# Attention steps of a decoder layer in new orders: cross softmax one step later, projection in the step of its row

## The edit

Each engine's `body` gets a new order. The lags stay the same, but some work of a unit moves to another step: the projection is done in the step of its row (`xT` in place of `proj` on TensorE), the output projection `project` and its copy one step later (`q` in place of `out`), cross maxima, soften, exponentials and turns one step later (`pv_x` in place of `q`), the cross eviction and normalise one step later (`on_x`, `st_x`). The first half of the cross weighed sums goes ahead of the cross scores, the second half behind them. What step 33 no longer does is written out behind it. The diff, cut to the new orders (what is left out are the same lines at their old places and the bodies of blocks that only move):

GpSimd:

```diff
             def body(t, u, live):
-                if live("q"):
...
-                    nc.gpsimd.tensor_scalar(xn["s"][:], x_all[:, u["q"], :], mv[i][:, 0, 0:1], None,
...
-                if t == 1:
                     pool.wait_ge(sem("px_rs"), px_turn(t))
                     pool.wait_ge(sem("px_mean"), px_turn(t))
+                if live("norm"):
                     normed("p", t, u["norm"], xn["p"][:], "p_xT")
                 if live("proj"):
...
                         hmask_sb[:, 0:HG].unsqueeze(1).unsqueeze(3).broadcast_to([P, NB, HG, S]), ALU.mult).then_inc(sem("s_khd"), 1)
+                if live("st_x"):
+                    normed("x", t, u["st_x"], h_all[:, u["st_x"], :], None)
+                if live("xb"):
...
+                    nc.gpsimd.tensor_tensor(x_all[:, u["xb"], :], x_all[:, u["xb"], :], obias[:], ALU.add).then_inc(sem("p_xb"), 1)
                 if live("on_x"):
                     pool.wait_ge(sem("x_on"), at(u["on_x"]))
...
+                    nc.gpsimd.tensor_scalar(xn["s"][:], x_all[:, u["q"], :], mv[i][:, 0, 0:1], None,
+                                            ALU.subtract).then_inc(sem("s_xn"), 1)
...
```

TensorE:

```diff
-            def cross_weighed(u):
-
-                pe.wait_ge(sem(f"l_vx{u % RING}"), V_UNIT * (u // RING + 1))
-                weigh("x", u, 0, vx[:, u % RING, :])
-                weigh("x", u, 1, vx[:, u % RING, :])
+            def cross_weighed(u, halves=(0, 1)):
+
+                if 0 in halves:
+                    pe.wait_ge(sem(f"l_vx{u % RING}"), V_UNIT * (u // RING + 1))
+                for g in halves:
+                    weigh("x", u, g, vx[:, u % RING, :])
...
             def body(t, u, live):
+                if live("soft_s"):
+                    turn("s", u["soft_s"], 0)
+                    turn("s", u["soft_s"], 1)
+                if live("q"):
+                    project(u["q"])
+                if live("on_x"):
+                    turn_back("x", u["on_x"])
+                if live("xT"):
...
+                    nc.tensor.transpose(ps_xT, xn["p"][:], id_sb[:]).then_inc(sem("p_xT"), 1)
+                if live("soft_s"):
+                    pe.wait_ge(sem("p_v"), at(u["soft_s"]))
+                    weigh("s", u["soft_s"], 0, v_s[u["soft_s"] % 2][:])
+                    weigh("s", u["soft_s"], 1, v_s[u["soft_s"] % 2][:])
+                if t == 1:
+                    keep_clock(3, bank[3])
+                if live("S_s"):
+                    pe.wait_ge(sem("s_khd"), at(u["S_s"]))
+                    scores("s", u["S_s"], pT, k_s)
+                if live("pv_x"):
+                    turn("x", u["pv_x"], 0)
+                    turn("x", u["pv_x"], 1)
+                if live("soft_s"):
+                    turn_back("s", u["soft_s"])
                 if t == LAG["q"]:
                     keep_clock(2, bank[3])
                 if live("q"):
                     query(u["q"])
-                if live("proj"):
-                    pe.wait_ge(sem("p_xnT"), at(u["proj"]))
+                if live("xT"):
+                    pe.wait_ge(sem("p_xnT"), at(u["xT"]))
...
                 if t in (1, 2, 3):
                     keep_clock(1 if t == 1 else 4, bank[3])
+                if live("pv_x"):
+                    cross_weighed(u["pv_x"], (0,))
                 if live("q"):
                     cross_scores(u["q"])
                 if live("pv_x"):
+                    cross_weighed(u["pv_x"], (1,))
                 if live("out"):
                     turn_output(u["out"])
...
             phase_a(body, last=LAST_FULL)
+
+            pe.wait_ge(sem("s_prT"), G * U)
+            turn_rows(0)
+            project(U - 2)
+            turn_back("x", U - 4)
+            turn("x", U - 3, 0)
+            turn("x", U - 3, 1)
```

ScalarE, behind the copies pT and v_s of the projection:

```diff
                 if live("soft_s"):
+                    exp("s", u["soft_s"], 0)
+                    exp("s", u["soft_s"], 1)
+                if live("on_x"):
+                    evicted("x", u["on_x"])
+                if live("q"):
+                    output(u["q"])
+                if live("soft_s"):
                     turned("s", u["soft_s"], 0)
                     turned("s", u["soft_s"], 1)
                 bulk_of_step(t)
...
                     nc.scalar.copy(xnT[:], ps_xT).then_inc(sem("p_xnT"), 1)
+                if live("pv_x"):
+                    exp("x", u["pv_x"], 0)
...
                     nc.scalar.copy(kx_second, zero[:, 0:1].broadcast_to([P, CHUNK * NB * HG * S])).then_inc(sem("kx_zero1"), 1)
+                if live("pv_x"):
+                    exp("x", u["pv_x"], 1)
+                if live("soft_s"):
+                    evicted("s", u["soft_s"])
+                if live("pv_x"):
+                    turned("x", u["pv_x"], 0)
+                    turned("x", u["pv_x"], 1)
                 if live("q"):
+                    query(u["q"])
```

VectorE:

```diff
                     moments("p", u["norm"])
+                if live("st_x"):
+                    normalise("x", u["st_x"])
+                if live("norm"):
+                    mean_variance("p", t, u["norm"])
+                if live("pv_x"):
+                    mean_variance("s", u["pv_x"] + LAG["q"], u["pv_x"])
+                if live("soft_s"):
+                    maxima("s", u["soft_s"])
+                if live("st_x"):
+                    dve.wait_ge(sem("x_x"), at(u["st_x"]))
+                    moments("x", u["st_x"])
                 if live("out"):
                     invert("s", u["out"])
+                if live("st_x"):
+                    mean_variance("x", t, u["st_x"])
+                if live("soft_s"):
+                    soften("s", u["soft_s"], 0)
+                    soften("s", u["soft_s"], 1)
+                if live("out"):
                     normalise("s", u["out"])
+                if live("pv_x"):
+                    maxima("x", u["pv_x"])
+                if live("pv_x"):
+                    soften_both("x", u["pv_x"])
                 if live("q"):
...
                     nc.vector.tensor_tensor(x_all[:, u["q"], :], ps_wo, x_all[:, u["q"], :], ALU.add).then_inc(sem("s_x"), 1)
+                if live("on_x"):
+                    invert("x", u["on_x"])
                 if live("q"):
                     dve.wait_ge(sem("s_x"), at(u["q"]))
                     moments("s", u["q"])
...
+            mean_variance("s", U + 1, U - 3)
+            normalise("x", U - 5)
+            maxima("x", U - 3)
+            soften_both("x", U - 3)
             moments_x(U - 5)
```

More of the change, by code:

```diff
@@ L469, in body @@
                     nc.gpsimd.tensor_tensor(rs[i][:, 1:3], ve[:, 1:3], mhalf[:], ALU.pow).then_inc(sem("px_rs"), 1)
-                if t == 1:
+                if live("norm") or live("st_x"):
                     pool.wait_ge(sem("px_rs"), px_turn(t))
                     pool.wait_ge(sem("px_mean"), px_turn(t))
+                if live("norm"):
                     normed("p", t, u["norm"], xn["p"][:], "p_xT")
@@ L480, in body @@
                         hmask_sb[:, 0:HG].unsqueeze(1).unsqueeze(3).broadcast_to([P, NB, HG, S]), ALU.mult).then_inc(sem("s_khd"), 1)
[L481 to L485, removed]
+                if live("st_x"):
+                    normed("x", t, u["st_x"], h_all[:, u["st_x"], :], None)
+                if live("xb"):
+                    if u["xb"] == 0:
+                        pool.wait_ge(sem("obias"), 1)
+                    pool.wait_ge(sem("p_xn"), at(u["xb"]))
+                    nc.gpsimd.tensor_tensor(x_all[:, u["xb"], :], x_all[:, u["xb"], :], obias[:], ALU.add).then_inc(sem("p_xb"), 1)
                 if live("on_x"):
@@ L748, in body @@
                     keep_clock(1 if t == 1 else 4, bank[3])
-                if live("on_x"):
-                    turn_back("x", u["on_x"])
+                if live("pv_x"):
+                    cross_weighed(u["pv_x"], (0,))
                 if live("q"):
                     cross_scores(u["q"])
-                if live("soft_s"):
-                    turn("s", u["soft_s"], 0)
-                    turn("s", u["soft_s"], 1)
                 if live("pv_x"):
[L757 to L761, removed]
-                if live("xT"):
-                    pe.wait_ge(sem("p_xn"), at(u["xT"]))
-                    if u["xT"] >= 1:
-                        pe.wait_ge(sem("p_v"), u["xT"])
-                        pe.wait_ge(sem("p_pT"), u["xT"])
-                    nc.tensor.transpose(ps_xT, xn["p"][:], id_sb[:]).then_inc(sem("p_xT"), 1)
+                    cross_weighed(u["pv_x"], (1,))
                 if live("out"):
                     turn_output(u["out"])
-                if t == FIRST_HT:
-                    pe.wait_ge(sem("s_prT"), G * U)
-                    turn_rows(0)
-                if live("soft_s"):
-                    turn_back("s", u["soft_s"])
-                if live("out"):
-                    project(u["out"])
-                if t == 1:
-                    keep_clock(3, bank[3])
-                if live("S_s"):
```

(30 more changed lines are left out.)

59 lines of the change are left out of this document (21 added, 38 removed).

## The program it belongs to

```python
x = x + _L0_attn_ref(_layernorm(x), Wv, bv, Wo, bo)     # q = k = v = one projection, 16 heads of 8, softmax, output projection
x = x + _L0_xattn_ref(_layernorm(x), ctx_1024, ctx_1024)  # keys and values are the context itself, 16 heads, no projection
x = x + _L0_ffn_ref(_layernorm(x), ...)                  # a shared SwiGLU and one of 7 experts per token
```

## The kernel as it stood

| | us |
|---|---|
| median of 3 runs | 435.97 |
| profiled execution | 433.87 |
| its span | 431.9 |
| TensorE matmul busy | 414.1 (96%) |
| VectorE busy | 318.9 (74%) |
| ScalarE busy | 300.6 (70%) |
| GpSimd busy | 281.3 (65%) |

### Profiler output for the unedited kernel

The page is one execution under the profiler, slowest core; times in us unless marked ns, Lnnn a source line. Parts: engine busy times, 40 slices in busy tenths (PEclk is TensorE's granted clock), DMA queues, the critical chain, the costliest instruction groups (busy, mean ns, idle before and its releaser), DMA issues.

```text
span 431.9 us, 16168 instructions
## 1 busy us (share of the span) xinstructions
PE 414.1 (96%) x5545; PEld 307.5 (71%) x5546; DVE 318.9 (74%) x790; ACT 300.6 (70%) x683; POOL 281.3 (65%) x471
## 2 busy tenths in 40 slices
PE   8899999999999999999999999899999899999996
PEld 5545655655556555555565666689999899999995
DVE  7568999999999899999999998585434444444444
ACT  7858888888888788888888986532223466666641
POOL 8556868868778688687887855247777464444441
PEclk9999999999999999999999999999999999999999
DMA  5253434534445445454443449942223355530001
GB/s 104 46 85 46 62 66 54 79 51 54 89 64 73 91 65 93 75 70 75 47 61 43 46 61 183 289 96 84 85 87 93 92 135 144 141 96 26 28 31 51
DMA packets 180195, 35.21 MB, mean 82 GB/s; under 512 B 145491, under 2 KB 177622, under 8 KB 180128
## 3 DMA queue, kind: packets, MB, share of 16 engines
q1 hardware_dynamic: 170096, 24.54, 35.7%
q0 software_dynamic: 2816, 6.10, 4.1%
q10 hardware_dynamic: 7216, 3.69, 3.1%
HBM read 20.86 MB, written 15.67 MB: 85 GB/s over the span
## 4 chain that ended last, share of the span: by engine, by line
PE 74%; DMA 8%; SPq 5%; issue 4%; ACT 3%; DVE 3%; POOL 2%; POOLq 0%; DVEq 0%; ACTq 0%
PE psum L816 20%; PE psum L628 11%; PE psum L619 11%; PE psum L875 10%; PE psum L640 7%; SPq L195 5%; DMA attention_out<-on_s 5%; PE psum L650 4%; PE psum L734 2%; DMA orow<-attention_out 2%; PE psum L722 2%; ACT oT_s L974 1%; PE psum L695 1%; PE psum L741 1%; PE psum L911 1%
## 5 line engine op out<-in xcount | busy, mean ns | idle before, releaser
L1386 DVE TENSOR_TENSOR gT<-gT,psum 128x384 f32<-128x384 f32 x66 | 36.5, 554 | 69.6 <-ACT gT L1107 40.5
L1107 ACT ACTIVATE gT<-psum 128x384 f32<-128x384 f32 x70 | 34.0, 487 | 46.8 <-PE psum L816 39.0
L580 POOL DMA_INDIRECT out<-yrow,token x38 | 37.0, 973 | 40.0 <-DVE yrow L1519 35.3
L478 POOL TENSOR_TENSOR k_s<-pT,hmask_sb 128x1024 f32<-128x1024 f32 x32 | 60.9, 1903 | 1.4 <-ACT pT L1023 1.4
L875 PE MATMUL psum<-wdn_sb,gT 128*128 (+1 forms) x420 | 58.3, 275 | 0.0
L816 PE MATMUL psum<-fhT,wtile 128*128 128x128 f32 x456 | 57.1, 275 | 0.0
L816 PEld LDWEIGHTS psum<-fhT,wtile 128*128 128x128 f32 x456 | 53.9, 192 | 0.0
L875 PEld LDWEIGHTS psum<-wdn_sb,gT 128*128 128x128 f32 x420 | 52.5, 192 | 0.6 <-issue 0.4
L444 POOL TENSOR_SCALAR xn_s<-rows_all,mv 128x128 f32<-128x128 f32 x30 | 18.3, 609 | 50.2 <-DVE mv L1194 40.6
L816 PE MATMUL psum<-hT_all,wup_sb 128*128 128x128 f32 x384 | 48.4, 276 | 1.4 <-ACT gT L1107 1.4
L968 ACT COPY prT_x<-psum 128x512 f32<-128x512 f32 x62 | 33.4, 589 | 21.0 <-PE psum L628 20.8
(11 more groups left out here) (183 smaller groups left out, 873.3 us busy)
## 6 DMA issues: line engine op xcount, KB each, us to landing
ring<-sorted_rows SPq DMA_DIRECT2D x30, 130.0 KB
sorted_rows<-nowhere_row SPq DMA_DIRECT2D x38, 65.0 KB, 2.3
wup_sb<-in_wup SPq DMA_DIRECT2D x7, 352.0 KB, 10.4
ring<-in_ctxv SPq DMA_DIRECT2D x64, 32.0 KB, 3.4
attention_out<-on_s SPq DMA_DIRECT2D x62, 32.0 KB, 2.7
orow<-attention_out SPq DMA_DIRECT2D x31, 64.0 KB
sorted_rows<-nowhere_row SPq DMA_DIRECT2D x3, 650.0 KB, 9.6
cross_keys<-in_ctxk ACTq DMA_DIRECT2D x14, 128.0 KB, 3.1
```

Source lines behind the costliest of these rows:

```text
L478: nc.gpsimd.tensor_tensor(k_s[:], pT[:].rearrange("p (b k) -> p b k", b=NB).unsqueeze(2).broadcast_to([P, NB, HG, S]), hmask_sb[:, 0:HG].u ...
L580: pool.indirect_dma_start(out=out, out_offset=bass.IndirectOffsetOnAxis(ap=token[p][:, 0:1], axis=0), in_=yrow[p][:, :], in_offset=None, b ...
L1386: nc.vector.tensor_tensor(g, g, ps_up[p][:, 0:CH * P], ALU.mult).then_inc(sem("f_g"), 1)
```

## Expected

TensorE's full queue was taken as the bound, VectorE close behind. 21 steps -13.0, eight SyncE steps -3.0, start +1.9, end +5.2: together -8.9 us, from a median of 435.97 to 427 us; range 420 to 436.

## On the chip

Faster: a run takes 1.6% less time than it did.

| | kernel before | changed kernel |
|---|---|---|
| median of 10 runs each, same chip | 435.62 us | 428.72 us (425.10 to 430.16) |
| ratio, with 95% interval | | 0.9835 [0.9805, 0.9866] |
| once more on another chip, 7 and 4 runs | 436.92 us | 430.38 us, ratio 0.9859 [0.9789, 0.9929] |
| profiled execution, span | 433.87, 431.9 us | 430.11, 427.9 us |

What follows compares the result with a forecast made beforehand.

Steps and rivals of the forecast that it cites:

- the twelve steps: From turn s of step 15 to that of step 27; by the forecast's prices eight at 7.5 us, four at 7.2.
- The step: TensorE's reordered queue: start-to-start times sum to 6.89, with shape changes 7.2 us a step (ends 6.9 and 7.55).
- The cut of weigh x: TensorE, weigh x split around scores x: seven shape changes a step for eight, so the cut is paid for elsewhere.
- The tightest loop: Scores x, maxima, soften, residual, xn_s, query, back to scores x: 7.06 us against TensorE's 7.2, margin 0.14.
- Rival 2: GpSimd's xn_s comes late by 0.6 us in each step: a step of 7.8, time 440 us, slower; chance 0.12.
- SyncE's eight steps: SyncE's queue, cycles from 118.11 to 181.12 us: 59.9 us for eight, 7.5 a step (ends 7.2 and 7.9).
- Rival 1: SyncE holds more than its eight steps: the 15 steps 9 to 23 stay at 7.75, time 433 us; chance 0.15.
- The start: Up to turn s(2): ScalarE's clearing delays the first rows; turn s(2) at 30.4 for 28.52, +1.9 us (ends 0.5, 3.3).
- the clearing: ScalarE clears half of the key ring in step 2, 3.62 us, now ahead of the oT_s copy; turn_back s(0) near 19.4.
- The end: Last turn s to last projection: scores x(29) 4.5 us after that turn instead of 1.02 before, +5.2 (ends 4.5 and 6).
- The good ends of the range: Step 6.95, eight at 7.3, start +0.5, end +5 together: -16.8 us and 419; low end put at 420.

Runs made afterwards that it cites:

- the second profile: Changed kernel unchanged, profiled again with the second set of runs, on another chip: profiled execution 430.11 us, span 427.9; median 430.38 us, ratio 0.9859.
- the memset: Changed kernel with a memset of 512 columns added on GpSimd in each step right ahead of xn_s: a regular step took 7.34 us, against 7.00.
- the joined writes: Changed kernel with the two prefill writes of a step issued as one of twice the size: steps 15 to 27 87.19 us, time 424.30 us, ratio 0.9726.

## Looking back

### Why the prediction came out as it did

The terms of the sum, against the spans of the second profile:

| term | forecast | measured |
|---|---|---|
| start, to turn s(2) | +1.9 | +3.93 |
| 17 steps outside 15 to 26 | 120.5 | 118.84 |
| the twelve steps (8 at 7.5, 4 at 7.2) | 88.8 | 93.11 |
| last turn s to last projection | 10.2 | 10.82 |
| behind it | 0 | -0.38 |

**The step.** The mechanism was right: TensorE's queue without a gap (one more transpose made the step longer by all that it takes there), and the wait for oT_s gone. 7.2 was 0.2 too much. The shape changes cost what was taken (weigh s 0.59 for 0.47, each half of weigh x 0.34 and 0.36 for 0.24); the short operations were counted too high: turn_back, query and the transpose of xn_p stand 0.20 to 0.22 apart, for 0.26 and 0.27. Steps 4, 5 and the last went the other way: 6.69, 6.95 and 6.89 for 6.3, 6.8 and 6.6.

**The cut of weigh x.** That the cut is paid for elsewhere was the wrong way to count: with the same order otherwise, weigh x left whole ahead of scores x has one change less, and 0.14 of TensorE less. What it buys, the cross loop kept off the path, was not in the prediction.

**The tightest loop.** 7.06 against 7.2, a margin of 0.14 at xn_s, was near (0.17 by the memset). In part that is luck: the loop is 7.34 - 0.51 = 6.83 by that run and TensorE's step 7.00, so both sides were 0.2 too long and the difference held. Rival 2 had its place right, and its lateness of 0.6 did not come. The loop through the cross exponentials, which the prediction did not work out, is as close: 7.13 without the cut, and with it scores x starts 0.22 earlier.

**SyncE's eight steps** is the step that failed: twelve at 7.76, not eight at 7.5. Eight were taken since in those SyncE had hardly waited before; they are the ones with wo_turn. Two prefill writes stand in steps 14 to 25, and in a step of 7.0 instead of 7.7 those without wo_turn were late too. The number of items alone does not say so. With the issues as short as they can be seen (the read 3.36 after the write, orow 0.42, keys 1.38, two prefill writes 0.83, wo_turn 0.43 and the small pauses) a cycle is 6.6 us, which would fit. What does not fit are the lengths in this stretch: reads 3.3 to 5.0 after the write, keys in up to 2.6, two prefill writes in up to 1.66. The prediction took such lengths in for the eight steps alone; why they come, no run shows. That SyncE's issues are one cause the joined writes show (5.9 less in the profile, and 424.3 us); the landing of the write is another, and the half clock of steps 17 and 25, each 1.4 over a regular step, a third in the second profile. Rival 1's price (7.75) was right and its steps (9 to 23) were not: with one prefill write, up to step 13, the steps stay at 7.00 to 7.26.

**The start** missed its end of 3.3 too. The chain through the clearing was right (turn_back at 19.84, forecast 19.4; turn s(1) at 25.03, forecast 24.2, the half clock between 20 and 24 us in it). What was left out is row 0's trip through memory: turn_output(0) waited 1.00 us for orow and held turn s(2) with it. Of the 2.05 that turn s(2) came late against the forecast's 30.4, turn s(1) had 0.8 already.

**The end** (+5.2, measured +5.80) lay within its ends. The regular steps' surplus of 1.7 made up for part of the two misses; the timed median has 6.9 of the 8.9 us, the spans of the two profiled executions 4.0. So a median as near to the forecast as 428.7 to 427 owes something to misses that offset each other and to the scatter of the runs. (The good ends of the range add up to -16.6, not -16.8, which moves no bound.)

### What to carry to other kernels

When an order makes the bound engine faster, count every other queue's items step by step against the new length, not only where it was full before, and with the stretched lengths that the trace shows beside the short ones: SyncE's list of steps with two writes was in the program, but by the short lengths it would have fitted. Two engines with a tenth of idle time each can close a loop that is within 0.2 us of the bound; adding a small dummy in front of one instruction measures the margin. A transfer that nobody waits for still stands in front of one that somebody does; joining two writes of the same bytes into one issue was the cheapest gain here, and the clearing put behind the copy that somebody waits for the next.

### What the runs showed that had not been expected

One write of 130 KB is issued in 0.40 us, two of 65 KB in 0.83; a load of 64 KB issued in 0.43 us put off the next write's landing from 3.4 to as much as 5.0 us. After 2.7 us of waiting in step 2 TensorE's granted clock was 0.50 (1.2 GHz) from 22 to 24 us, and the matmuls that are there to keep it up stood behind that wait. The same happened in the middle of the steps: after waits of 2.34 and 1.80 us for orow the granted clock was 0.50 for some 3 us, and the next step took 8.36 and 8.37 us for 7.00. In two executions of one program the twelve steps had the same sum with the long ones in other places, one with such stretches and one without; why a step of 9.31 comes at 16 in one and 8.93 at 21 in the other stays open.
